# One shared power and shift product for two layer norms of a convolution and mixture-of-experts block, with the first norm taken one period ahead

### What does this kernel compute?

```python
def _ln_c(v, eps=1e-06):                       # first norm, over the 128 channels
    m = jnp.mean(v, axis=1, keepdims=True)
    s = jnp.var(v, axis=1, keepdims=True)
    return (v - m) / jnp.sqrt(s + eps)
def _ln_t(v, eps=1e-05):                       # second norm, over the 128 channels of a token
    ...
# convolution: C, G, K, R = 128, 16, 7, 4
h = jnp.einsum('bchw,oc->bohw', xk, reduce_w) + reduce_b[None, :, None, None]
kern = jnp.einsum('bchw,oc->bohw', h, span_w) + span_b[None, :, None, None]
out = (kern.reshape(b, G, 1, K * K, Ho, Wo) * patches).sum(axis=3)
# experts: router, top 2 of 8, then
h = jax.nn.silu(h1) * h3
y = jnp.einsum('neh,ech->nec', h, w2)
out = jnp.einsum('ne,nec->nc', gates, y)
# the block
x = x + conv(_ln_c(x))
t = to_tokens(x)
t = t + ffn(_ln_t(t))
```

### Which lines change?

The small tiles of the two norms (`veps`, `rstd`, `negmean`, `shift`) become halves of one tile each, and `minus_half` is twice as wide. GpSimd does one power and one product per period p, at step 9, for the second norm of tile p-1 and the first norm of tile p+2. In program order, the sums of the first norm for tile p+2 stand in steps 0 to 3 of period p, and its application in steps 13 and 14. Tiles 0 and 1 have a power of their own ahead of period 0, so there are 31 powers and 31 products in place of 56 each.

```diff
@@ -87,8 +87,16 @@
     return p * TAPS + j
 
 
-J_X1, J_STAT2, J_RSTD2, J_NORM2, J_XN2, J_LG = 5, 6, 9, 11, 14, 17
-J_STAT1, J_RSTD1, J_NORM1, J_XN, J_H = 0, 4, 6, 9, 21
+J_X1, J_STAT2, J_RSTD, J_NORM2, J_XN2, J_LG = 5, 6, 9, 11, 14, 17
+J_XN, J_H = 9, 21
+
+STAT1_AT = [FIRST, FIRST + 14] + [at(t - 2, 0) for t in range(2, TILES)]
+NORM1_AT = [FIRST + 6, FIRST + 20] + [at(t - 2, J_NORM2 + 2) for t in range(2, TILES)]
+
+POWERS = [(FIRST + 4, [("ln1", 0)]), (FIRST + 18, [("ln1", 1)])]
+for _p in range(TILES + 1):
+    POWERS.append((at(_p, J_RSTD), [("ln1", _p + 2)] * (_p + 2 < TILES) + [("ln2", _p - 1)] * (_p > 0)))
+POWER_OF = {tile: n for n, (_, tiles) in enumerate(POWERS) for tile in tiles}
 
 
 PIECE_AT = [FIRST + j for j in (4, 4, 8, 10, 22)] + [1, 4]
@@ -308,7 +316,7 @@
         tri = sb("tri", [1, EXPERTS + 1, EXPERTS])
         blk = sb("blk", [1, 3, BMAX])
         start_row = sb("start_row", [1, EXPERTS])
-        minus_half = sb("minus_half", [SUB, SUBS])
+        minus_half = sb("minus_half", [SUB, 2, SUBS])
         eps = {k: sb(f"eps_{k}", [SUB, 1]) for k in ("ln1", "ln2")}
 
         xn = sb("xn", [C, 2 * IMG])
@@ -323,10 +331,7 @@
         unused = {k: sb(f"unused_{k}", [SUB, 2, SUBS, C]) for k in ("ln1", "ln2")}
         total = {k: sb(f"total_{k}", [SUB, SUBS]) for k in ("ln1", "ln2")}
         square = {k: sb(f"square_{k}", [SUB, SUBS]) for k in ("ln1", "ln2")}
-        veps = {k: sb(f"veps_{k}", [SUB, SUBS]) for k in ("ln1", "ln2")}
-        rstd = {k: sb(f"rstd_{k}", [SUB, SUBS]) for k in ("ln1", "ln2")}
-        negmean = {k: sb(f"negmean_{k}", [SUB, SUBS]) for k in ("ln1", "ln2")}
-        shift = {k: sb(f"shift_{k}", [SUB, SUBS]) for k in ("ln1", "ln2")}
+        veps, rstd, negmean, shift = (sb(n, [SUB, 2, SUBS]) for n in ("veps", "rstd", "negmean", "shift"))
 
         lg = sb("lg", [SUB, GMAX, EXPERTS])
         lexp = sb("lexp", [SUB, GMAX, EXPERTS])
@@ -378,7 +383,8 @@
         s_setp = sem("s_setp")
         s_setv = sem("s_setv")
         s_stat = {k: sem(f"s_stat_{k}") for k in ("ln1", "ln2")}
-        s_rstd = {k: sem(f"s_rstd_{k}") for k in ("ln1", "ln2")}
+        s_rstd = sem("s_rstd")
+        s_shift = sem("s_shift")
         s_norm = {k: sem(f"s_norm_{k}") for k in ("ln1", "ln2")}
         s_bank = sem("s_bank")
         s_bank_out = sem("s_bank_out")
@@ -425,6 +431,14 @@
 
         def h_at(m, which):
             return kern_ps[0:HC, which, 0, :] if PAIR[m] else (h1_ps, h3_ps)[which][0:HC, :]
+
+        def side(stage):
+            return ("ln1", "ln2").index(stage)
+
+        def sides(n):
+
+            stages = [side(stage) for stage, _ in POWERS[n][1]]
+            return slice(min(stages), max(stages) + 1)
 
         def in_psum(g):
             return ROUTER_AT[g] + TABLE_OFF[-1] < CONV_END
@@ -696,7 +710,7 @@
             act_f = nc.scalar.activation
 
             act.wait_ge(s_setp, 1)
-            act_f(veps["ln1"][:, 0:1], eps["ln1"][:], ACT.Square)
+            act_f(veps[:, 0, 0:1], eps["ln1"][:], ACT.Square)
 
             def bank_use(use):
                 name, t = use
@@ -757,17 +771,17 @@
                 elif part == 1:
                     act.wait_ge(st, n + 1)
                     if t:
-                        act.wait_ge(s_rstd[stage], 2 * t)
-                    act_f(negmean[stage][:], total[stage][:], ACT.Copy, scale=-1.0 / C).then_inc(st, 1)
+                        act.wait_ge(s_shift, POWER_OF[(stage, t - 1)] + 1)
+                    act_f(negmean[:, side(stage), :], total[stage][:], ACT.Copy, scale=-1.0 / C).then_inc(st, 1)
                 elif part == 2:
                     act.wait_ge(st, n + 2)
                     for q in range(SUBS):
-                        i = act_f(unused[stage][:, 1, q, :], src[:, q, :], ACT.Square, bias=negmean[stage][:, q:q + 1],
+                        i = act_f(unused[stage][:, 1, q, :], src[:, q, :], ACT.Square, bias=negmean[:, side(stage), q:q + 1],
                                   accum_out=square[stage][:, q:q + 1])
                     i.then_inc(st, 1)
                 else:
                     act.wait_ge(st, n + 3)
-                    act_f(veps[stage][:], square[stage][:], ACT.Identity, scale=1.0 / C, bias=eps[stage][:, 0:1]).then_inc(st, 1)
+                    act_f(veps[:, side(stage), :], square[stage][:], ACT.Identity, scale=1.0 / C, bias=eps[stage][:, 0:1]).then_inc(st, 1)
 
             def exponentials(g):
                 n = len(GROUPS_OF[g]) * SUBS
@@ -796,7 +810,7 @@
                 src = xt[:, t % 4] if stage == "ln1" else x1[:, t % 3]
                 dst = xn_tok if stage == "ln1" else rows_x[:, t % XN2RING, :, 0, 0:C]
                 if half == 0:
-                    act.wait_ge(s_rstd[stage], 2 * (t + 1))
+                    act.wait_ge(s_shift, POWER_OF[(stage, t)] + 1)
                     if stage == "ln1":
                         act.wait_ge(s_xin[t % 4], 16 * (t // 4 + 1))
                         if t:
@@ -804,7 +818,8 @@
                     elif t >= XN2RING:
                         act.wait_ge(s_scat[t % XN2RING], 16 * 2 * SUBS * (t // XN2RING))
                 for k in (2 * half, 2 * half + 1):
-                    i = act_f(dst[:, k, :], src[:, k, :], ACT.Identity, bias=shift[stage][:, k:k + 1], scale=rstd[stage][:, k:k + 1])
+                    i = act_f(dst[:, k, :], src[:, k, :], ACT.Identity, bias=shift[:, side(stage), k:k + 1],
+                              scale=rstd[:, side(stage), k:k + 1])
                 if half:
                     i.then_inc(s_norm[stage], 1)
 
@@ -833,14 +848,15 @@
                 for use in BANK_AT.get(S, []):
                     bank_use(use)
                 for k in range(4):
-                    if j == J_STAT1 + k and p + 1 < TILES:
-                        stat("ln1", p + 1, k)
+                    if S - k in STAT1_AT:
+                        stat("ln1", STAT1_AT.index(S - k), k)
                     if j == J_STAT2 + k and 0 <= p - 1 < TILES:
                         stat("ln2", p - 1, k)
-                if J_NORM1 <= j < J_NORM1 + 2 and p + 1 < TILES:
-                    normalise("ln1", p + 1, j - J_NORM1)
                 if J_NORM2 <= j < J_NORM2 + 2 and 0 <= p - 1 < TILES:
                     normalise("ln2", p - 1, j - J_NORM2)
+                for half in range(2):
+                    if S - half in NORM1_AT:
+                        normalise("ln1", NORM1_AT.index(S - half), half)
                 if j == J_NORM2 + 4 and 0 <= p - 1 < TILES:
                     twin(p - 1)
                 for g in range(NG):
@@ -1126,14 +1142,15 @@
             k.then_inc(s_setp, 1)
             pool.wait_ge(s_setp, 2)
 
-            def rsqrt(stage, t):
-
-                pool.wait_ge(s_stat[stage], 4 * (t + 1))
-                if t:
-                    pool.wait_ge(s_norm[stage], t)
-                g_.tensor_tensor(rstd[stage][:], veps[stage][:], minus_half[:], ALU.pow).then_inc(s_rstd[stage], 1)
-                pool.wait_ge(s_rstd[stage], 2 * t + 1)
-                g_.tensor_tensor(shift[stage][:], negmean[stage][:], rstd[stage][:], ALU.mult).then_inc(s_rstd[stage], 1)
+            def rsqrt(n):
+
+                for stage, t in POWERS[n][1]:
+                    pool.wait_ge(s_stat[stage], 4 * (t + 1))
+                    if t:
+                        pool.wait_ge(s_norm[stage], t)
+                g_.tensor_tensor(rstd[:, sides(n), :], veps[:, sides(n), :], minus_half[:, sides(n), :], ALU.pow).then_inc(s_rstd, 1)
+                pool.wait_ge(s_rstd, n + 1)
+                g_.tensor_tensor(shift[:, sides(n), :], negmean[:, sides(n), :], rstd[:, sides(n), :], ALU.mult).then_inc(s_shift, 1)
 
             def add(t, k):
                 u = BY_POOL[t][k]
@@ -1172,10 +1189,9 @@
 
             for S in range(FIRST, END):
                 p, j = divmod(S, TAPS)
-                if j == J_RSTD1 and p + 1 < TILES:
-                    rsqrt("ln1", p + 1)
-                if j == J_RSTD2 and 0 <= p - 1 < TILES:
-                    rsqrt("ln2", p - 1)
+                for n, (step, _) in enumerate(POWERS):
+                    if S == step:
+                        rsqrt(n)
                 if 0 <= p < TILES and j in BY_POOL[p][1:]:
                     add(p, BY_POOL[p].index(j))
                 if S in SCATTER_AT:
```

### What does the profiler show before the change?

One profiled execution on the slowest core, in us unless ns is written; L12 is line 12 of the kernel. 1 busy time (PEld: TensorE's weight loads), 2 busy tenths in 40 slices (PEclk: granted clock), 3 DMA queues, 4 the chain that ended last, 5 costly groups with the idle time before them and its releaser, 6 DMA issues.

```text
span 1465.9 us, 23321 instructions
## 1 busy us (share of the span) xinstructions
PE 1247.6 (85%) x7763; PEld 1027.1 (70%) x7763; DVE 1119.5 (76%) x1663; ACT 582.1 (40%) x1961; POOL 1082.7 (74%) x781
## 2 busy tenths in 40 slices
PE   5898998978988989899898998899989877788781
PEld 3677777767867777777777777777777766676561
DVE  7999999998898988888889798888898954232220
ACT  5334333333443434534345353354434343333230
POOL 4767787765785878787788687867878867856565
PEclk9999999998999999999999999999999988899996
DMA  4111111121242322433224232343322446666652
GB/s 127 61 42 54 57 58 52 58 79 55 39 106 59 86 63 61 101 69 86 60 61 104 65 92 57 62 100 83 73 54 53 108 102 181 129 162 146 140 118 24
DMA packets 93347, 120.42 MB, mean 82 GB/s; under 512 B 11531, under 2 KB 72428, under 8 KB 93082
## 3 DMA queue, kind: packets, MB, share of 16 engines
q1 hardware_dynamic: 53802, 90.97, 20.6%
q0 software_dynamic: 39424, 27.96, 13.8%
HBM read 78.92 MB, written 42.65 MB: 83 GB/s over the span
## 4 chain that ended last, share of the span: by engine, by line
PE 43%; DVE 27%; issue 12%; POOL 10%; DMA 5%; ACT 3%; DVEq 0%; SPq 0%; POOLq 0%; ACTq 0%
PE acc_ps L650 14%; PE kern_ps L635 13%; DVE prod L901 12%; PE bank L583 7%; POOL out L1169 7%; DVE kern_ps L895 4%; DMA out<-y_tok,idx 4%; PE h_ps L672 2%; PE h_ps L673 2%; PE h_ps L676 2%; DVE hid L1074 2%; DVE prod L898 2%; POOL acc_p L1148 1%; DVE kern_ps L1047 1%; DVE xf_lo L1099 1%
## 5 line engine op out<-in xcount | busy, mean ns | idle before, releaser
L901 DVE TENSOR_TENSOR prod<-kern_ps,xn 128x896 f32<-128x896 f32 x592 | 627.0, 1082 | 49.6 <-PE kern_ps L635 47.2
L635 PE MATMUL kern_ps<-h_stack,span 98*128 98x448 f32 x1372 | 465.8, 424 | 107.8 <-DVE prod L901 66.2
L1148 POOL TENSOR_TENSOR acc_p<-acc_p,prod 128x896 f32<-128x896 f32 x180 | 414.3, 2302 | 77.5 <-DVE prod L901 74.1
L1169 POOL DMA_INDIRECT out<-y_tok,idx x224 | 351.4, 1569 | 136.0 <-issue 60.0
L650 PE MATMUL acc_ps<-ident_sb,prod 128*112 128x128 f32 x2960 | 394.9, 277 | 0.0
L650 PEld LDWEIGHTS acc_ps<-ident_sb,prod 128*112 128x112 f32 x2960 | 347.2, 135 | 38.1 <-DVE x L1106 7.5
L635 PEld LDWEIGHTS kern_ps<-h_stack,span 98*128 98x128 f32 x1372 | 224.4, 198 | 198.0 <-DVE prod L901 113.2
L1157 POOL DMA_INDIRECT xs<-rows_x,slots x224 | 219.0, 978 | 53.4 <-issue 32.1
L583 PEld LDWEIGHTS bank<-w2b,hid 114*128 114x128 f32 x1344 | 182.8, 203 | 47.0 <-DVE xf_lo L1099 21.1
L583 PE MATMUL bank<-w2b,hid 114*128 114x128 f32 x1344 | 190.8, 289 | 23.8 <-DVE xf_lo L1099 12.1
L832 ACT ACTIVATE silu<-h_ps 114x512 f32<-114x512 f32 x132 | 78.9, 598 | 243.7 <-PE h_ps L676 243.7
(11 more groups left out here) (157 smaller groups left out, 1342.4 us busy)
## 6 DMA issues: line engine op xcount, KB each, us to landing
wb<-wexp SPq DMA_DIRECT2D x56, 684.0 KB, 4.8
xb<-xs SPq DMA_DIRECT2D x56, 264.0 KB, 3.3
w2b<-in_w SPq DMA_DIRECT2D x56, 171.0 KB
xt<-in_x SPq DMA_DIRECT2D x28, 224.0 KB, 3.4
out<-x SPq DMA_DIRECT2D x28, 224.0 KB, 2.7
wexp<-wb SPq DMA_DIRECT2D x8, 684.0 KB
xs<-rows_x,slots POOLq DMA_INDIRECT x224, 2.4
out<-y_tok,idx POOLq DMA_INDIRECT x224
```

The costliest lines, as they stand in the source:

```text
L635: last = mm(kern_ps[:, g % 2, i, 0:N], span[:, k * C:(k + 1) * C], h_stack[:, t % 2, :], start=True, stop=True)
L901: v.tensor_tensor(pair_rows(dst), kern.rearrange("p i (r w) -> p i r w", w=W), taps, ALU.mult).then_inc(s_prod, 1)
L1148: g_.tensor_tensor(acc_p[:], acc_p[:], prod[:, (t * TAPS + u) % PRING, :], ALU.add).then_inc(s_padd, 1)
L1169: g_.indirect_dma_start(out=out, out_offset=bass.IndirectOffsetOnAxis(ap=idx[:, b % XBRING, q:q + 1], axis=0), in_=y_tok[:, b % 2, q * C:( ...
```

### What were the times without the change?

| | us |
|---|---|
| Median of 3 runs | 1472.53 |
| Lowest and highest run | 1470.37, 1472.70 |
| The profiled execution, its own time | 1467.69 |
| The profiled execution, its span | 1465.9 |
| TensorE busy | 1247.6 (85%) |
| VectorE busy | 1119.5 (76%) |
| GpSimd busy | 1082.7 (74%) |
| ScalarE busy | 582.1 (40%) |

### What was predicted before the run?

VectorE and TensorE were taken to set the steady pace, and a chain through ScalarE the start. 1472.5 us plus 9.7 for the start minus 5 given back came to near 1477 us, range 1466 to 1485 us.

### Faster or slower?

Slower: a run takes 0.79% more time than it did.

| | before | after |
|---|---|---|
| Median, us | 1471.45 (4 runs) | 1483.97 (4 runs, 1482.86 to 1486.0) |
| Ratio to before | 1 | 1.0079, 95% interval 1.0057 to 1.0101 |
| Profiled execution, its span, us | 1465.9 | 1482.3 |
| VectorE busy, us | 1119.5 | 1127.6 |
| GpSimd busy, us | 1082.7 | 1067.9 |

The change made the kernel 12.5 us slower (0.8%). The two spans differ by 16.4 us, because the profiled execution of before (1467.69 us) was 3.8 us under its median; a difference of a few microseconds between single profiles is therefore weak evidence.

A forecast was written before the change was run, and what follows sets the result against it.

The forecast's parts named there:

- the delay at the start: Before the first product: tile 1's norm ahead of tile 0's hidden copy costs 8.9 us, a later weight piece 0.8 us more.
- 5.6 us were forecast: ScalarE's start, from tile 1's data at 17.76 us: sums 3.3, power and product 1.24, half the norm 0.8, hand-overs 0.3 us.
- 8.9 us: At the start, how much later tile 0's hidden copy begins: at 23.4 us, against 14.57 us before.
- nothing behind takes up the delay: After the start: no slack seen that takes up the 9.7 us, so all of it reaches the kernel's time.
- the 5 us back from the shared powers: Steady part: fewer powers and products on GpSimd and a shorter ScalarE wait for the shift together give 5 us back.
- a shorter wait of ScalarE for the shift: Second norm: the first norm's 2 us leave the steps between sums and power; part of ScalarE's 43.0 us wait goes.
- the forecast's bounds of 5 and 31 us: GpSimd time removed: 31 us if eight columns cost what four do, only 5 us if the power goes by columns.
- The forecast's way to a faster kernel: Wide power no dearer than narrow; 31 us off GpSimd and shorter shift waits shorten 28 periods by 0.6 us each, 17 us.

### Why the time ended in the range and above the sum

The main cause is the delay at the start. The change puts ScalarE's work and waiting for tile 1, 8 to 10 us, ahead of the hidden copy of tile 0, a copy by ScalarE without which VectorE's first product cannot begin. The kernel before with that order alone took 1483.17 us, as long as the whole change (1483.97 us). Beside it, the shared powers gave nothing back. With them, instructions of VectorE on SBUF (the on-chip memory) alone, above all the subtraction of the experts' weights, wait longer behind GpSimd's additions; with that subtraction two steps later the changed kernel took 1471.91 us, ratio 1.0006, instead of 1483.97 us, ratio 1.0079.

**The delay at the start, forecast as 9.7 us, was right in mechanism and near in size.** From the arrival of tile 1's data to the hidden copy, 5.6 us were forecast; it took 5.71 us in the changed kernel (16.39 to 22.10 us) and as much in the kernel before with nothing changed but that order (18.34 to 24.05 us). The copy came 7.5 us later than before and not 8.9 us (8.8 by the forecast's own terms), because the data came 1.4 us sooner than in the trace of before. The first product came 8.3 us later and the end of tile 0 10.55 us later. That the last figure lies near 9.7 us is partly luck: 2.3 us of it arose in period 0, at a granted TensorE clock of 0.96 instead of 1.00. The kernel with that order alone ended tile 0 10.04 us late and took 1483.17 us, ratio 1.0084 (1.006 to 1.0107). The forecast also said that nothing behind takes up the delay. It stood unreduced at 9.1 to 9.2 us through tile 7 between two kernels that differ in it alone, both with the subtraction moved; then one period at a clock of 1.00 instead of 0.90 paid 4.25 us of it back. At the end three pairs of kernels that differ in the start alone lay 12.4, 7.5 and 4.0 us apart, each to about 4 us.

**The step that failed is the 5 us back from the shared powers.** The forecast took them from GpSimd's time and from a shorter wait of ScalarE for the shift; no row gave their size. Neither came. With the early start in both kernels, the one with shared powers took 1483.97 us and the one without 1483.17 us, by the ratios 0.7 us less (give or take 5 us). GpSimd was 14.8 us less busy, inside the forecast's bounds of 5 and 31 us, but it waited 15.5 us more for VectorE's products and 21.7 us more for ScalarE's variance (10.5 us of these once, at the start). ScalarE's wait for the shift grew from 43.0 to 47.5 us. Over tiles 8 to 26 the change was worth nothing: VectorE's addition of `x` to the tile's sum came 14.17 us late in tile 8 and 14.67 us late in tile 26. And there was a cost that the forecast had not in its sum. With the shared powers alone, and tile 1's norm put back behind the start, the kernel took 1477.55 us, ratio 1.0052 (1.0035 to 1.0068): 5 to 10 us slower than before.

**The cost goes with VectorE held by GpSimd, and in part with the TensorE clock.** The subtraction alone takes 0.85 us. In every profile, where it was held, it ended 0.73 or 0.74 us after the end of a GpSimd addition of 2.1 us. Before, it took 2.54 to 2.87 us in periods 3 to 6, and TensorE stood idle 1.5 to 1.8 us behind it; with the shared powers it took 3.21 to 3.24 us, and TensorE stood idle 2.2 us. One edit, the subtraction two steps later, brought the shared-power kernel without the early start from 1477.55 to 1465.63 us, ratio 0.9955 (0.9936 to 0.9974), while the kernel before gained about 1 us from it. A theory that the shared power loses by waiting for two norms allows no such gain: GpSimd's wait for the variance stayed, 30.8 us without the edit and 25.6 us with it.

The holds alone do not make up the sums. The four subtractions of periods 3 to 6 took 2.0 us more with the shared powers alone than before, and all eight 16.7 us against 16.1 us; from the end of tile 0 to that of tile 7 that kernel lost 5.4 us, at a granted clock of 0.95 against 0.96. The gain of 14 us is larger than the 9.5 us by which the eight subtractions became shorter, and the granted clock rose from 0.95 to 0.99 in the same stretch. That the holds bring the lower clock about is likely, but not shown, as the clock did not fall after each of them.

The Trainium skill, "SBUF — State Buffer", section "Who interferes with whom", says that a VectorE instruction with two SBUF inputs contends with a GpSimd instruction that reads SBUF, and that one with at most one SBUF input outside the two-port modes does not. The traces here agree: the products, whose weights lie in PSUM, kept their 1.08 us beside the same additions (1.07 to 1.09 us in all 592), and the subtraction, with both inputs in SBUF, went from 0.85 to 3.24 us.

**What the shared power is worth without the holds.** With the subtraction two steps later in both, and the early start in neither, the shared-power kernel was 5.3 us (give or take 3.7 us) faster than the kernel with separate powers. That is the size forecast, but hardly the mechanism: two of the latter's subtractions, in periods 0 and 5, still took 2.58 and 3.33 us instead of 0.86 us, which is 4.2 us, and of the former's lead of 4.4 us at tile 5, 1.9 us arose by the end of tile 0 and 2.5 us in tile 5. So most of what GpSimd was spared seems to stay spare. Adding 51.4 us of power to GpSimd cost 13 us (give or take 7 us), and with it VectorE's busy time rose by 9.8 us. A lower clock went with it too: 0.92 instead of 1.00 in period 0.

**The forecast's way to a faster kernel, 1465 us by periods 0.6 us shorter, did not occur.** It needed a wide power as cheap as the narrow one, and it took 1.67 us against 1.04 us; and it needed shorter periods, and those of tiles 9 to 26 together became 0.5 us longer.

**What stays open.** The parts do not add: 12.4 us for the start alone and 7.6 us for the shared powers alone stand against 11.6 us for both by the ratio. At tile 7 the lags nearly add, 9.3 and 3.4 us against 14.3 us; the later tiles differ by steps of 1.2 to 1.6 us that come and go with the granted clock, and no run here controls it. Nor does a run part the shared power from the new places of the first norm's sums and application, which came with it in every kernel; that it is the shared power that shifts GpSimd's additions against VectorE's instructions is argued, not shown.

### What carries over to other kernels?

Work moved ahead of the first iteration goes on the critical path of an in-order engine, whatever slack it has later: read from the timeline of the start when its data arrive and what stands behind it in the same engine's list. Time taken from an engine that waits for another may be worth nothing, as here; look also at what its new order collides with. Where VectorE and GpSimd run side by side, look in the trace for VectorE instructions on SBUF alone whose longest is several times their shortest, and try another place for these first.

### What did the runs show of the hardware?

- GpSimd's power on 112 partitions took 1.04 us for 4 columns and 1.67 us for 8, the product 0.20 us for either. So the four further columns of the power cost 0.63 us.
- A VectorE instruction held by GpSimd is counted as busy in the profile, not as idle: the subtraction of 0.85 us stood as 3.24 us of busy time, and one of four numbers (1x4) as 0.15 us at one place and 2.8 to 3.1 us at four others. VectorE's busy time therefore rose (by 8.1 us) with no work added.
- The hold goes both ways: in period 2 of the kernel before, the subtraction began at 99.30 us and took 0.86 us, and the GpSimd addition that began at 99.46 us took 2.66 us instead of 2.1 us.
- The granted TensorE clock decided some 4 us in one period of 47 us: the same 240 matmuls in 47.47 us at 0.90 and in 43.22 us at 1.00.
